# Decoding the nearest code by an indirect DMA among the sampling gathers

## What was changed

The index of the nearest code, which VectorE finds per pixel, is used directly by an indirect DMA that fetches the code's embedding row (1 KB for each of 128 pixels) from DRAM. GpSimd issues it after gathers 8, 26, 44 and 62 of the tile that follows the chunk's own. TensorE turns two quarters' rows to channels by transposes, and VectorE adds two quarters at once. The last image's rows are issued after all gathers. The one-hot comparison, its broadcast and the 16 matmuls per quarter with the transposed table in SBUF go, and so does the load of that table.

```diff
 # GpSimd
+            def tile(b, k, slot, part, table, vq=None):
+                n = b * TILES + k
+                pool.wait_ge(S["idx_ready"], n + 1)
+                pool.wait_ge(S["samp_ready"], n + 1)
+                hold(pool)
+                for j in range(GK):
+                    pool.indirect_dma_start(
+                        gath[:, slot, j, :], None, table[:, :],
+                        bass.IndirectOffsetOnAxis(ap=idx[:, slot, j:j + 1].bitcast(U32), axis=0))\
+                        .then_inc(S[f"gath{part}{slot}"], 16)
+                    if vq is not None and j % (GK // QT) == VQ_AT:
+                        row(*vq, j // (GK // QT))
+            def row(pi, s, q):
+                m = (pi * CHUNKS + s) * QT + q
+                pool.wait_ge(S["vq_idx"], m + 1)
+                pool.wait_ge(S["vq_q"], (pi * CHUNKS + s) * 2 + q // 2 + 1)
+                hold(pool)
+                pool.indirect_dma_start(qrow[:, q, :], None, t["embT"][:, :],
+                                        bass.IndirectOffsetOnAxis(ap=i8[:, q, 0:1], axis=0))\
+                    .then_inc(S[f"vrow{q}"], 16)
...
+                with pool.Fori(0, CHUNKS // 2) as i:
+                    for k in range(2):
+                        tile(b, i * 2 + (k + 1), 1 - k, 0, tab, None if first else (b - 1, i * 2 + k))
...
             image(B - 1, 1)
+            with pool.Fori(0, CHUNKS) as s:
+                for q in range(QT):
+                    row(B - 1, s, q)
 # TensorE
-            def spread(pi, s, q):
-                m = (pi * CHUNKS + s) * QT + q
-                pe.wait_ge(S["vq_diag"], m + 3)
-                mm(psO[:, q % 2, P:2 * P], ones_m, dg).then_inc(S["vq_bc"], 1)
+            def decoded(pi, s, two):
+                m = (pi * CHUNKS + s) * 2 + two
+                for q in range(two * 2, two * 2 + 2):
+                    pe.wait_ge(S[f"vrow{q}"], (pi * CHUNKS + s + 1) * 16)
+                pe.wait_ge(S["vq_upd"], m + 1)
+                for h in range(CH):
+                    for q in range(2):
+                        o = h * C + q * P
+                        ins = pe.transpose(psM[:, o:o + P], qrow[:, two * 2 + q, h * P:(h + 1) * P], ident)
+                ins.then_inc(S["vq_q"], 1)
...
-                pe.wait_ge(S["vq_hot"], m + 1)
-                for h in range(CH):
-                    for k in range(CB):
-                        ins = mm(psM[:, C + h * P:C + (h + 1) * P], embT[:, k, h * P:(h + 1) * P], hot[:, k, :],
-                                 k == 0, k == CB - 1)
-                ins.then_inc(S["vq_q"], 1)
             def vq_b(pi, s, q, par):
-                if q + 1 < QT:
-                    spread(pi, s, q + 1)
                 if q + 2 < QT:
                     scores(pi, s, q + 2)
+                if q >= 2:
+                    decoded(pi, s, q - 2)
 # VectorE
-                dve.tensor_copy(idf[:, :], i8[:, 0:1]).then_inc(S["vq_own"], 1)
-                dve.wait_ge(S["vq_own"], w.next())
-                w.end()
-                dve.tensor_scalar(dg, ident, idf[:, :], None, ALU.mult).then_inc(S["vq_diag"], 1)
...
-                dve.tensor_tensor(hot, psO[:, q % 2, P:2 * P].unsqueeze(1).broadcast_to([P, CB, P]),
-                                  code.unsqueeze(2).broadcast_to([P, CB, P]), ALU.is_equal)\
-                    .then_inc(S["vq_hot"], 1)
+            def updated(pi, s, two, par):
+                m = (pi * CHUNKS + s) * 2 + two
+                dve.wait_ge(S["vq_q"], m + 3)
+                xq = xp[:, par, :, two * 2 * P:(two + 1) * 2 * P]
+                dve.tensor_tensor(xq, psM[:, :].rearrange("p (h n) -> p h n", h=CH), xq, ALU.add)\
+                    .then_inc(S["vq_upd"], 1)
             def vq_b(pi, s, q, par):
-                m = (pi * CHUNKS + s) * QT + q
-                if q + 1 < QT:
-                    nearest(pi, s, q + 1)
-                dve.wait_ge(S["vq_q"], m + 1)
-                xq = xp[:, par, :, q * P:(q + 1) * P]
-                dve.tensor_tensor(xq, psM[:, C:2 * C].rearrange("p (h n) -> p h n", h=CH), xq, ALU.add)\
-                    .then_inc(S["vq_upd"], 1)
+                if q >= 2:
+                    updated(pi, s, q - 2, par)
```

More of the change, by code:

```diff
@@ L57 @@
                   ("base", NOFF),
-                  ("trow", TILES), ("gidx", GK), ("code", CB), ("mhalf", 1)):
+                  ("trow", TILES), ("gidx", GK), ("mhalf", 1)):
     COLS[_name] = slice(_at, _at + _n)
@@ L80, in constants @@
     c[:, COLS["gidx"]] = np.repeat(np.arange(G), K2)[None]
-    c[:, COLS["code"]] = p[:, None] + np.arange(CB)[None] * P
     c[:, COLS["mhalf"]] = -0.5
@@ L98, in end @@
         assert self.n == self.per, (self.n, self.per)
-W_STEPS, CONV_STEPS, LN_STEPS, NORM_STEPS, VQ_STEPS, Q_STEPS, A_STEPS, X_STEPS = 18, 2 * K2, 9, 8, 3, 3, 4, 6
+W_STEPS, CONV_STEPS, LN_STEPS, NORM_STEPS, Q_STEPS, A_STEPS, X_STEPS = 18, 2 * K2, 9, 8, 3, 4, 6
 HK = GK // 2
 SPLIT = 6
+VQ_AT = 8
 LOADS = 16 * 15
@@ L137, in const @@
             return cst[:, COLS[name]]
-        ident, ones_m, group_m, valid, code = (const(k) for k in ("ident", "ones", "group", "valid", "code"))
+        ident, ones_m, group_m, valid = (const(k) for k in ("ident", "ones", "group", "valid"))
         w_in = sb("w_in", [P, CH, C])
@@ L202, in build @@
         emb = big[:, 0:2048].rearrange("p (h k) -> p h k", h=CH)
-        embT = big[:, 2048:4096].rearrange("p (k c) -> p k c", k=CB)
+        qrow = big[:, 2048:3072].rearrange("p (q c) -> p q c", q=QT)
         sc = big[:, 4096:6144].rearrange("p (s k) -> p s k", s=2)
-        hot = big[:, 6144:7168].rearrange("p (k n) -> p k n", k=CB)
         qT = big[:, :].rearrange("p (h n) -> p h n", h=CH)
@@ L210, in build @@
         m8 = sb("m8", [P, 8])
-        i8 = sb("i8", [P, 8], U32)
-        x2c, idf = sb("x2c", [P, 2]), sb("idf", [P, 1])
+        i8 = sb("i8", [P, QT, 8], U32)
+        x2c = sb("x2c", [P, 2])
         kmx, qmx, qsm = sb("kmx", [P, CH]), sb("qmx", [P, HEADS]), sb("qsm", [P, HEADS])
@@ L218, in build @@
         xmm = sb("xmm", [P, 2])
-        dg = R3[:, 2 * C:2 * C + P]
         km = sb("km", [P, CH, CHUNKS])
@@ L251, in build @@
             "vector": {"f_stat": 1, "tab_evac": 2, "of_used": 2, "samp_ready": 2, "x1_ready": 1, "big_free": 1, "vq_sc": 2,
-                       "vq_diag": 2, "km_red": 1, "q_sub": 1, "q_acc": 1, "o_upd": 1, "l_red": 1, "a_ttr": 2,
+                       "vq_upd": 1, "km_red": 1, "q_sub": 1, "q_acc": 1, "o_upd": 1, "l_red": 1, "a_ttr": 2,
                        "a_out": 1, "xp_rel": 2, "tab_free": 2, "x1_free": 1, "off_stored": 1, "out_free": 1},
             "scalar": {"f_applied": 1, "q_ev": 1, "q_T": 1, "l_ev": 1},
-            "tensor": {"proj": 1, "tab_mm": 3, "vq_mm": 2, "km_mm": 1, "q_mm": 1, "q_ctx": 1, "l_mm": 1},
+            "tensor": {"proj": 1, "tab_mm": 3, "vq_mm": 2, "vq_q": 2, "km_mm": 1, "q_mm": 1, "q_ctx": 1, "l_mm": 1},
         }
@@ L262, in build @@
             emb_ld big_free xp0 xp1 xp_rel xst st_done
-            vq_gt vq_sq vq_mm vq_x2 vq_sc vq_own vq_diag vq_bc vq_hot vq_q vq_upd
+            vq_gt vq_sq vq_mm vq_x2 vq_sc vq_own vq_idx vrow0 vrow1 vrow2 vrow3 vq_q vq_upd
             km_gn km_mm km_red km_own km_row km_rowc
@@ L585, in post_start @@
                 sp.dma_start(e2, e2_d.rearrange("o k -> (o k)").partition_broadcast(P)).then_inc(S["emb_ld"], 16)
-                sp.dma_start(embT, t["embT"].rearrange("(k p) c -> p k c", p=P)).then_inc(S["emb_ld"], 16)
                 sp.dma_start(w_qkv, t["w_qkv"].rearrange("(h p) n -> p h n", p=P)).then_inc(S["emb_ld"], 16)
@@ L672, in image @@
                 hold(pool)
[L673 to L678, removed]
+                tab = tables[odd]
+                tile(b, 0, 0, 0, tab)
+                if not first:
+                    lower(1, b * TILES)
+                with pool.Fori(0, CHUNKS // 2) as i:
+                    for k in range(2):
+                        tile(b, i * 2 + (k + 1), 1 - k, 0, tab, None if first else (b - 1, i * 2 + k))
+                for k in range(CHUNKS + 1, SPLIT * 2):
+                    tile(b, k, k % 2, 0, tab)
+                tile(b, SPLIT * 2, 0, 1, tab)
+                lower(0, b * TILES + SPLIT * 2)
+                tile(b, SPLIT * 2 + 1, 1, 1, tab)
+                with pool.Fori(SPLIT + 1, TILES // 2) as i:
+                    for k in range(2):
+                        tile(b, i * 2 + k, k, 1, tab)
             image(0, 0, first=True)
@@ L721, in scored @@
                     act.wait_ge(S["vq_mm"], m + 3)
-                    act.wait_ge(S["vq_diag"], m + 1)
+                    act.wait_ge(S["vq_sc"], m + 1)
                     act.activation(x2c[:, q % 2:q % 2 + 1], psO[:, q % 2, 0:1], ACT.Copy).then_inc(S["vq_x2"], 1)
@@ L916, in scores @@
                 ins.then_inc(S["vq_mm"], 1)
-            def spread(pi, s, q):
-                m = (pi * CHUNKS + s) * QT + q
-                pe.wait_ge(S["vq_diag"], m + 3)
```

(50 more changed lines are left out.)

## The program it belongs to

```python
def _L1_conv_ref(x, embeddings):                     # embeddings: 256 x 1024
    xf = x.reshape(-1, x.shape[-1])
    dis = jnp.sum(xf * xf, -1, keepdims=True) + jnp.sum(embeddings * embeddings, 0, keepdims=True) \
        - 2.0 * jnp.matmul(xf, embeddings)
    indices = jnp.argmin(dis, axis=-1)
    return jnp.take(embeddings.T, indices, axis=0)
...
x = x + _L0_conv_ref(_gn(x), ...)   # samples 9 points x 8 groups per pixel, bilinear
x = x + _L1_conv_ref(_gn(x), L1_conv_embeddings)
x = x + _L2_conv_ref(_gn(x), ...)
x = x + _L3_conv_ref(_gn(x), ...)
```

## The kernel as it stood

| what | before |
|---|---|
| time, median of 3 runs | 26643.33 us (26637.62 to 26647.94) |
| time of the profiled execution | only its span is recorded, 34082.8 us |
| GpSimd busy | 18741.4 us (55%), 18436 instructions |
| VectorE busy | 13727.5 us (40%) |
| TensorE busy (matmul) | 8767.5 us (26%) |
| ScalarE busy | 3824.8 us (11%) |
| DMA, mean over the span | 55 GB/s; gathers 12.8% of 16 engines' span |

### Its profile

The page is one execution under the profiler, slowest core; times in us unless marked ns, Lnnn a source line. Parts: engine busy times, 40 slices in busy tenths (PEclk is TensorE's granted clock), DMA queues, the critical chain, the costliest instruction groups (busy, mean ns, idle before and its releaser), DMA issues.

```text
span 34082.8 us, 144403 instructions
## 1 busy us (share of the span) xinstructions
PE 8767.5 (26%) x30664; PEld 6047.8 (18%) x30664; DVE 13727.5 (40%) x18638; ACT 3824.8 (11%) x7806; POOL 18741.4 (55%) x18436
## 2 busy tenths in 40 slices
PE   2011222312222222231222312223122221222225
PEld 1011111211112111121111211112111211111113
DVE  3324333354423544235432354323543335442454
ACT  1000000021000210002100021000210002100123
POOL 5756645555455554556555565455555556555650
PEclk6555565655656556565555655556555565565566
DMA  2211111211112111121111211112111121111211
GB/s 71 61 55 57 53 48 55 63 55 56 48 56 63 56 54 48 56 61 57 53 52 54 62 56 53 52 54 63 56 53 55 50 64 57 50 48 46 61 52 37
DMA packets 1065007, 1875.06 MB, mean 55 GB/s; under 512 B 328689, under 2 KB 567537, under 8 KB 1064562
## 3 DMA queue, kind: packets, MB, share of 16 engines
q0 software_dynamic: 589824, 1209.14, 12.8%
q1 hardware_dynamic: 474738, 661.42, 5.9%
HBM read 1564.11 MB, written 305.14 MB: 55 GB/s over the span
## 4 chain that ended last, share of the span: by engine, by line
issue 40%; another core or an unknown queue 27%; DVE 15%; PE 6%; POOL 5%; ACT 3%; SPq 2%; DVEq 1%; DMA 0%; ACTq 0%; POOLq 0%
POOL gath L657 5%; DVE samp L1450 4%; DVE gath L1443 3%; PE psF L885 3%; PE psP L885 2%; DVE R L1335 2%; PE psM L885 1%; ACT R L700 1%; DVE wx L1265 1%; ACT wx L805 1%; SPq L274 1%; DVEq L1335 0%; DVEq L1334 0%; DVE R L1315 0%
## 5 line engine op out<-in xcount | busy, mean ns | idle before, releaser
L657 POOL DMA_INDIRECT gath<-table,idx x18432 | 18741.2, 1017 | 14203.0 <-DVE idx L1407 8397.2
L1450 DVE TENSOR_REDUCE samp<-gath 128x128 f32<-128x4608 f32 x512 | 4066.7, 7943 | 3.2
L1443 DVE TENSOR_TENSOR gath<-gath,wts 128x4608 f32<-128x4608 f32 x512 | 2534.3, 4950 | 1560.6 <-DMA gath<-table,idx 1495.6
L1472 DVE SCALAR_TENSOR_TENSOR x1t<-psS,cols,xr 128x128 f32<-128x128 f32 x512 | 155.8, 346 | 5647.1 <-remote 4478.1
L885 PE MATMUL psF<-w_in,stg 128*128 128x256 f32 x4352 | 1343.6, 477 | 1599.5 <-issue 832.5
L885 PE MATMUL psP<-wx,R 128*128 128x256 f32 x3072 | 1259.1, 569 | 1235.1 <-issue 892.0
L805 ACT ACTIVATE wx<-big,nb,x1c 128x1024 f32<-128x1024 f32 x1024 | 1260.1, 1232 | 2535.8 <-DVE dn L1265 1837.1
L1265 DVE CUSTOM_DVE_ANT_0 wx<-wx,big 128x1024 f32<-128x1024 f32 x1024 | 1241.8, 1224 | 549.3 <-issue 277.4
L885 PEld LDWEIGHTS psF<-w_in,stg 128*128 128x128 f32 x4352 | 1045.8, 246 | 1881.0 <-issue 1307.0
L1194 DVE TENSOR_REDUCE qmx<-psP 128x8 f32<-128x256 f32 x256 | 108.7, 425 | 3097.6 <-remote 2218.6
L885 PE MATMUL psM<-big 128*128 128x128 f32 x8192 | 1219.5, 320 | 438.1 <-DVE big L1157 394.6
(11 more groups left out here) (173 smaller groups left out, 14128.8 us busy)
## 6 DMA issues: line engine op xcount, KB each, us to landing
gath<-table,idx POOLq DMA_INDIRECT x18432
xp<-x SPq DMA_DIRECT2D x384, 512.0 KB
table<-R SPq DMA_DIRECT2D x238, 512.0 KB
x<-xp SPq DMA_DIRECT2D x128, 512.0 KB
R<-in_xT SPq DMA_DIRECT2D x112, 512.0 KB
xr<-in_xT SPq DMA_DIRECT2D x256, 128.0 KB
x<-x1t SPq DMA_DIRECT2D x256, 128.0 KB
out<-R SPq DMA_DIRECT2D x256, 128.0 KB
```

What stands on the lines that cost most here:

```text
L657: pool.indirect_dma_start(gath[:, slot, k, :], None, table[:, :], bass.IndirectOffsetOnAxis(ap=idx[:, slot, k:k + 1].bitcast(U32), axis=0))\
L1443: dve.tensor_tensor(quads, quads, wts[:, slot, k, :].rearrange("p k a -> p (k a)").unsqueeze(2) .broadcast_to([P, HK * 4, GC]), ALU.mult). ...
L1450: return dve.tensor_reduce(samp[:, j * P:(j + 1) * P].rearrange("p (g c) -> p g c", g=G // 2), gath[:, slot, j * HK:(j + 1) * HK, :].rearr ...
L1472: ins = dve.scalar_tensor_tensor(x1t[:, h, :], psS[:, 1, h, :], cols[:, 3, h:h + 1], xr[:, h, :], ALU.add, ALU.add)
```

## On the chip

New time over old: 1.0057, so slower.

The changed kernel takes 26790.51 us (median of 4 runs, 26789.33 to 26796.01) against 26643.37 us for the kernel before (26637.62 to 26647.94): a ratio of 1.0057, 95% interval 1.0045 to 1.007, or 147 us slower.

A forecast was written before the change was run, and what follows sets the result against it. The prediction took GpSimd's stream of sampling gathers to bound the kernel. From 26643 us it added 300 us for rows among the gathers and took off 105 us after the last gathers: about 26840 us, between 26500 and 27040 us.

The forecast's parts named there:

- What bounds the kernel: Sampling gathers on GpSimd: 18432 at 1.34 us each, 24.5 ms of the 26.6 ms measured without the profiler.
- The guess that about 1 ms of waits would stay: GpSimd waiting for VectorE's indices: of 8397.2 us profiled, about 1 ms was taken to remain in unprofiled runs.
- What the freed engines are worth: Beside the gathers, the work removed from VectorE and 34 TensorE records per quarter chunk were claimed to be worth nothing.
- The price of the rows: In GpSimd's queue amid the gathers: 224 added indirect DMAs at 1.34 us each, +300 us.
- That their waits are met in time: Rows among the gathers: fetched one tile after their chunk is scored, when VectorE has long finished that quarter.
- The tail: After the last image's gathers: a chunk falls from 43.1 to 30 us, 8 x 13 = about -105 us.
- The sum: Whole kernel: 26643 + 300 - 105 = about 26840 us; slower by over 0.2% given chance 0.65.
- The rival: Beside the scores, VectorE waits are real, rows cost nothing: about 26160 us, half effect 26400; faster by over 0.2% 0.22.

## Review

### Why the prediction was right

The main cause of the measured outcome: the kernel is bound by the time in which GpSimd issues its indirect DMAs, and the change puts 224 more of them into that stream. In the mean each occupies GpSimd for 0.963 us (215.8 us over 224) and needs 0.305 us of issue (68.3 us over 224), together 284 us. With these rows and the waits for them left out, 512 fixed rows loaded once per image in their place and all else of the change kept, the kernel took 26493.3 us, 297 us less than the whole change; with each of them fetched twice it took 27075.0 us, 284.5 us more.

- **What bounds the kernel.** The prediction took GpSimd's gathers for the bound, although the profile at hand showed 8397 us in which GpSimd waited for VectorE, because that profile's span was 7.4 ms longer than the timed runs. That was right: the same kernel profiled again had a span of 26643.3 us, and GpSimd waited for no engine until its last gather. The guess that about 1 ms of waits would stay was wrong; in its place a gather costs more than the stretched profile said, (19667.2 + 5831.7) / 18432 = 1.38 us instead of 1.34 us. The traces show where that comes from: 510 gathers ran beside one of the 512 multiplies by which VectorE weights the gathered rows, and took 4.5 us or more. In the stretched profile it was only 260, because during 252 of the multiplies GpSimd started no gather. What the long ones take above the median went from 1050 to 2019 us, which covers the gathers' 926 us more of busy time (18741.2 to 19667.2). Neither error enters the sum, which starts from the measured 26643 us.
- **What the freed engines are worth.** The prediction put the removed work of VectorE and TensorE beside the gathers at nothing. VectorE's busy time fell from 13698.0 to 13274.3 us between the unstretched profiles, TensorE's from 8307.0 to 7183.7 us, but VectorE had waited 8887.2 us for gathers. With the rows among the gathers left out, the last gather started 36 us earlier than in the kernel before (25462.4 against 25498.4 us), so at most about 36 us came from relief of this kind. No wait of GpSimd went, for it had none; the gathers themselves were busy for 40.6 us less (19667.2 to 19626.6).
- **The price of the rows.** Forecast 224 x 1.34 = 300 us; 284 us by the trace. The mean of 1.34 us holds the long gathers (up to 5.7 us), while no row took more than 1.07 us: there were 510 long gathers with no rows, with 224 and with 448, one for each multiply of VectorE beside the gathers, and no row stood beside such a multiply. That their waits are met in time also held: all 68.3 us ahead of the 224 rows are issue. TensorE waits 2941.6 us for these rows to come, which costs nothing: VectorE still waits 7394.1 us for gathers, and GpSimd waits for neither of them until its last gather.
- **The tail.** Forecast 13 us a chunk, 43.1 to 30 us, and 105 us in all. Between the unstretched profiles a chunk went from 40.9 to 28.3 us in the mean of seven, 12.6 us less. Both levels of the forecast were about 2 us too high, the first because it was read from a single, long chunk, the second an estimate whose terms the prediction doesn't give; that the two errors cancel in the difference is luck. The time from the last gather's start to the end went from 1144.9 to 1030.4 us, 114.5 us less: 88.3 us in these seven chunks, 17.4 us before the first chunk's statistics (111.1 to 93.7 us after the last gather's start) and 8.9 us behind the quantisation.
- **The sum.** Forecast +300 - 105 = +195 us; the traces give a last gather 25763.8 - 25498.4 = 265.4 us later and a tail 114.5 us shorter, +150.9 us, and the timed runs +147 us. The mis-sized terms are the rows (16 us too dear), the tail (about 10 us too small), and the gathers' own busy time, which fell by 19.5 us (19667.2 to 19647.7) and wasn't in the sum; all three point the same way and make the forecast about 45 us too slow. Over four unstretched profiles the gathers' busy time lies between 19626.6 and 19667.2 us; what moves it was not isolated.
- **The rival.** The strongest way to a faster kernel was that the waits for VectorE were real, so that rows would fall into idle time; that would have given 26160 to 26400 us. The profile taken again shows no such idle time, and the run with doubled rows shows that each further row is paid for.

The Trainium skill, page "DMA: Bandwidth & Descriptors", section "Anatomy of one DMA — SWDGE (gpsimd) path", puts a DMA issued from GpSimd at about 2.0 us plus bytes / 436e3; an estimate by it for a row fetch of 128 KB is 2.3 us. The trace has 2.6 to 2.9 us to landing, a little more. The same section calls descriptor generation "small, variable"; here the 0.946 us (the median) that GpSimd is busy per fetch, and not the landing, is what the change pays for among the gathers.

The Trainium skill, page "Perfetto Trace Analysis", section "DMA Instruction — SWDGE (GPSIMD)", says that the profiled end of such an instruction is the last descriptor written, not the data's arrival. The trace agrees: a row is busy for 0.946 us and lands after 2.7 us.

### What to carry to other kernels

Work moved off idle engines onto the engine that sets the end is paid in full, however small each piece is: count the pieces and multiply by the engine's rate, here about 1.27 us for an indirect DMA of 128 rows. Take the rate without the long instructions if, as here, their number doesn't grow with the pieces. The same exchange pays where that engine has nothing else to do: the tail alone gave 114 us back, so a change that takes the indirect fetch only there should keep about that much; it was not run. When a profile's span doesn't fit the timed runs, its waits are suspect: here one more profile of the same kernel showed none of 8397 us, while a gather's median duration was 944 ns in both. Means can move with the waits (1017 and 1067 ns).

An engine that GpSimd never waits for can still slow it: VectorE's multiplies beside the gathers cost it some 2 ms, told below, over ten times what this change moved. Taking those multiplies off VectorE, or giving them another form, was not tried.

### What the runs showed of the hardware

A fetch of 128 rows of 1 KB occupied GpSimd as long as one of 128 rows of 512 bytes: 946 and 944 ns in the median.

Most gathers take 0.94 us, but 510 of the 18432 take 4.5 to 5.8 us, and each of these runs beside one of the 512 multiplies of 128x4608 float32 elements by which VectorE weights the gathered rows (4.95 us in the mean). Two such pairs in the kernel before, from the timelines of VectorE and GpSimd (start, duration):

```profile
8475.58 4.96 DVE L1443 TENSOR_TENSOR gath<-gath,wts 128x4608 f32<-128x4608 f32 x1 [26.22 <-DMA gath<-table,idx]
8476.68 4.68 POOL L657 DMA_INDIRECT gath<-table,idx  x1 [0.30 <-issue]
...
8498.75 4.94 DVE L1443 TENSOR_TENSOR gath<-gath,wts 128x4608 f32<-128x4608 f32 x1
8499.14 5.37 POOL L657 DMA_INDIRECT gath<-table,idx  x1 [0.30 <-issue]
```

The long gather ends 0.82 us after the multiply, in both pairs and, within 0.01 us, in all 510 of the kernel before; the changed kernel, with its rows left out, as it is and with its rows doubled, has 510 as well. The two multiplies without a long gather come after the last gather. So in each multiply one gather that starts during it doesn't finish until the multiply has ended. Above the median of 944 ns the 510 take 2.02 ms of the 26.6 ms. VectorE's sums over the same 128x4608 elements, 7.9 us each, don't do this: of the 3130 gathers that start beside them all but 7 are short, and those 7 run into the next multiply. Why the multiply holds a gather up and the sum doesn't was not tried.
